# A one-core language-model tower: the last three output columns made from SBUF, more banks for the last down projections, filler matmuls near the start

## The chip, the core and the metric

The kernel runs on one NeuronCore of a Trainium2 chip. Its engines are TensorE (matmuls, PE in the profile; its weight loads are PEld), VectorE (DVE), ScalarE (ACT), GpSimd (POOL) and SyncE (SP), which here only issues transfers; 16 DMA engines move data between HBM and SBUF. Each engine runs its own instruction list in order and waits on semaphores. TensorE writes its products to PSUM, 128 partitions of eight banks. The metric is the time of one execution on the device in microseconds (us); the median of the runs counts.

## What is computed

The input x is 128 sequences of 128 token ids. The position of a token counts from the last separator, so every sequence position b (a column of the output) sees only rows 1 to b + 2 of a sinusoid table of 256 numbers a row. The rest is a transformer layer with a mixture of experts:

```
pos = j - last_sep + 2 (1 after padding);  h = table[pos]
h = h + out_proj(attention(layernorm(h)))       # 16 heads of 16, attention over the 128 sequences
scores = softmax(x @ router_w); topk_w, topk_idx = top_k(scores, 6)        # x = layernorm(h), 8 experts
y = sum_k topk_w * (silu(x @ w_gate) * (x @ w_up)) @ w_down  +  the same with the shared expert (width 256)
return h + y
```

Attention at column b runs between the 128 sequences, and two sequences with the same position have the same row there. So the kernel computes each distinct row once.

## The kernel before

**Compact rows.** Column b has b + 2 distinct rows (made even); over 128 columns that is 8448 rows, 66 tiles of 128 (T), or 22 chunks (c) of 384 rows, three tiles (t) each. Only at the end is each of the 128 x 128 output rows picked out of the compact ones.

**Start.** The table is normalised (VectorE, with GpSimd's power), transposed by TensorE (L411, L412), and projected to queries and keys (L421, once w_qk has landed) and values (L427; L429 for the one row left over). ScalarE copies queries and keys out with their bias (L680). Score matmuls (L441) of all heads fill eight banks; VectorE takes maxima (L855, L856), ScalarE the exponentials (L686). Four matmuls (L449) treat the row left over. Meanwhile VectorE and GpSimd compare positions with 1 to 128 and write one-hot matrices (`hots`, L837 and L1093) in 16 groups of eight columns. `HOT_POOL` and `HOT_DVE` say which engine makes which group. TensorE sums them into counts, how often each position occurs at each column, by matmuls with one output column (L464): groups 0 to 4, then the transposes of the exponentials (L470), then groups 5 to 15. The counts weight the softmax: its denominators are 16 matmuls (L483).

**Context.** For 16 groups of eight columns, TensorE forms the weighted values (L601), VectorE divides (L941), TensorE transposes (L496) and ScalarE stores the columns.

**Chunks.** The 22 chunks run one after the other, unrolled. In chunk c the loop over p = 0 to 4 handles two expert blocks (j = 2p, 2p + 1; the ninth and tenth blocks are the shared expert): `gate` and `up` (matmuls of 384 columns in three parts of high and low halves, L509 to L511), SiLU (ScalarE, L766), product (VectorE, L1015), the high half (ScalarE, L771) and the low half (GpSimd, L1162). The down projections lag by one p: `down(c, par, p - 1, t)` for the three tiles, six matmuls of 256 columns each, into bank 4 or 5 in turn. With U = 3p + t, down U waits until the add of U - 2 has emptied its bank; VectorE's adds are `add_experts` (L1027 and L1029 for routed experts, L1031 for the shared one). `after(engine, semaphore, n)` waits for a semaphore to reach n; `acc_done` counts the adds. While chunk c runs, the projection, normalisation and routing of chunk c + 1 are woven in, in banks 6 and 7 (`front_bank`); the last chunk has none of that.

**Output.** SyncE stores a finished chunk's rows to `compact_rows` in HBM (`store`, L382), GpSimd gathers from there, one indirect transfer per output column (`gather`, L1154), six columns per chunk, and SyncE writes them out (`write_out`, L387). Columns 125, 126 and 127 end in the last chunk, so they are gathered after it.

The lines of the end, as they stand before:

```
            store(NC - 1, 1)
            write_out(NC - 1, 1, REST, NB - REST)
```

The functions which the change touches follow, with the line numbers of the profile.

## Time and profile before

| | us |
|---|---|
| median of 3 runs | 934.67 (934.43 to 935.17) |
| the profiled execution | 934.01 |
| its span, first to last instruction | 932.0 |
| TensorE busy | 899.4 (97%) |
| VectorE busy | 712.3 (76%) |
| GpSimd busy | 563.8 (60%) |
| ScalarE busy | 329.7 (35%) |
| TensorE's share of the chain that ended last | 94% |

A line as L421 is a line of the program. A timeline row gives start, length, engine, line, operation, output and inputs with shapes, and in brackets how long the engine was idle before it and what released it.
### The profile page before, as it was taken

What the parts mean: (1) busy time and instruction counts of PE and PEld (TensorE: products, weight loads), DVE (VectorE), ACT (ScalarE), POOL (GpSimd) and SP (SyncE); (2) the same over time, 40 slices, a digit from 0 to 9 for tenths busy, and PEclk for the clock granted to TensorE, in tenths of its full rate; (3) what the DMA queues carried; (4) which work ended last, traced back from release to release, by engine and by line L of the source; (5) the groups of instructions that cost most, each with busy time, mean ns of one, the idle gap of its engine ahead of it and who ended that gap; (6) DMA issues with size and microseconds to landing.
All of it is one profiled execution on the core that took longest, in us unless ns stands there. A gap on an engine that the chain in (4) does not pass through costs nothing.

```text
span 932.0 us, 17832 instructions
## 1 busy us (share of the span) xinstructions
PE 899.4 (97%) x6290; PEld 874.6 (94%) x6290; DVE 712.3 (76%) x1737; ACT 329.7 (35%) x720; POOL 563.8 (60%) x602
## 2 busy tenths in 40 slices
PE   4999999999999999999999999999999999999993
PEld 3899989999999999999999999999999999999993
DVE  6576658778788788788788788788788788787772
ACT  3745742333333332332333323333333323323330
POOL 6597535466566666666666666665665666665552
PEclk9799999999999999999999999999999999999997
DMA  8900000012212212212212212212212212212212
GB/s 309 348 2 18 1 12 24 28 41 81 80 42 82 78 46 79 80 47 80 79 45 81 74 46 84 76 46 80 69 56 81 69 57 80 69 53 83 70 42 84
DMA packets 32060, 67.66 MB, mean 73 GB/s; under 512 B 4674, under 2 KB 22468, under 8 KB 31716
## 3 DMA queue, kind: packets, MB, share of 16 engines
q1 hardware_dynamic: 22516, 40.69, 11.8%
q0 software_dynamic: 9456, 25.83, 10.5%
q8 instruction: 51, 0.84, 0.4%
q14 instruction: 37, 0.30, 0.1%
HBM read 32.29 MB, written 34.21 MB: 71 GB/s over the span
## 4 chain that ended last, share of the span: by engine, by line
PE 94%; DVE 2%; DMA 1%; POOL 1%; issue 1%; ACT 0%; POOLq 0%; SPq 0%; DVEq 0%
PE psum L509 27%; PE psum L511 26%; PE psum L510 26%; PE psum L601 6%; PE psum L496 3%; PE psum L541 2%; DMA region<-in_w_qk 1%; PE psum L551 1%; PE psum L553 1%; PE psum L483 1%; PE psum L421 1%; PE psum L464 1%; PE psum L470 0%; DVE region L926 0%; DVE region L941 0%
## 5 line engine op out<-in xcount | busy, mean ns | idle before, releaser
L1162 POOL TENSOR_TENSOR hid_lo<-region,hid_hi 128x384 fp32r<-128x384 f32 x220 | 224.0, 1018 | 242.3 <-ACT hid_hi L771 241.6
L509 PE MATMUL psum<-xT_hi,wgu_hi 128*128 128x384 f32 x880 | 295.7, 336 | 0.0
L510 PE MATMUL psum<-xT_lo,wgu_hi 128*128 128x384 f32 x880 | 295.3, 336 | 0.0
L511 PE MATMUL psum<-xT_hi,wgu_lo 128*128 128x384 f32 x880 | 295.2, 335 | 0.0
L771 ACT ACTIVATE hid_hi<-region 128x384 fp32r<-128x384 f32 x220 | 115.6, 525 | 409.5 <-DVE region L1015 409.5
L509 PE MATMUL psum<-wdn_hi,hid_hi 128*128 128x256 f32 x660 | 192.3, 291 | 2.5 <-POOL hid_lo L1162 1.4
L511 PE MATMUL psum<-wdn_hi,hid_lo 128*128 128x256 f32 x660 | 185.8, 282 | 0.0
L510 PE MATMUL psum<-wdn_lo,hid_hi 128*128 128x256 f32 x660 | 185.6, 281 | 0.0
L509 PEld LDWEIGHTS psum<-xT_hi,wgu_hi 128*128 128x128 f32 x880 | 165.7, 188 | 0.3 <-ACT ctxT L741 0.3
L510 PEld LDWEIGHTS psum<-xT_lo,wgu_hi 128*128 128x128 f32 x880 | 165.7, 188 | 0.0
L511 PEld LDWEIGHTS psum<-xT_hi,wgu_lo 128*128 128x128 f32 x880 | 165.2, 188 | 0.0
L1015 DVE TENSOR_TENSOR region<-psum,region 128x384 f32<-128x384 f32 x220 | 122.0, 554 | 39.3 <-PE psum L511 35.8
L1154 POOL DMA_INDIRECT region<-compact_rows,out_idx x128 | 125.4, 980 | 40.4 <-POOL out_idx L1150 16.5
L766 ACT ACTIVATE region<-psum 128x384 f32<-128x384 f32 x220 | 107.5, 489 | 109.8 <-PE psum L511 109.8
L1027 DVE SCALAR_TENSOR_TENSOR region<-psum,small,region 128x256 f32<-128x256 f32 x264 | 125.6, 476 | 20.7 <-PE psum L511 18.2
L1029 DVE SCALAR_TENSOR_TENSOR region<-psum,small,region 128x256 f32<-128x256 f32 x264 | 127.8, 484 | 9.4
L509 PEld LDWEIGHTS psum<-wdn_hi,hid_hi 128*128 128x128 f32 x660 | 124.4, 188 | 11.0 <-issue 8.5
L510 PEld LDWEIGHTS psum<-wdn_lo,hid_hi 128*128 128x128 f32 x660 | 124.9, 189 | 0.0
L511 PEld LDWEIGHTS psum<-wdn_hi,hid_lo 128*128 128x128 f32 x660 | 124.8, 189 | 0.0
L1103 POOL DMA_INDIRECT region<-biased_rows,table_idx x66 | 66.3, 1005 | 24.4 <-POOL table_idx L1101 17.4
L918 DVE TENSOR_TENSOR xT_lo<-psum,xT_hi 128x256 fp32r<-128x256 f32 x66 | 27.8, 424 | 54.5 <-ACT xT_hi L754 54.4
L601 PE MATMUL psum<-region 128*128 128x128 f32 x512 | 66.7, 277 | 1.0 <-DVE small L932 0.8
(159 smaller groups left out, 1078.7 us busy)
## 6 DMA issues: line engine op xcount, KB each, us to landing
out<-region SPq DMA_DIRECT2D x20, 768.0 KB, 3.3
compact_rows<-keep SPq DMA_DIRECT2D x1, 8448.0 KB, 30.3
compact_rows<-region SPq DMA_DIRECT2D x22, 256.0 KB, 2.1
ctxT<-in_w_ffn SPq DMA_DIRECT2D x1, 4104.0 KB, 16.5
compact_rows<-region SPq DMA_DIRECT2D x22, 128.0 KB, 1.7
region<-compact_rows,out_idx POOLq DMA_INDIRECT x128, 3.3
region<-biased_rows,table_idx POOLq DMA_INDIRECT x66
region<-in_w_qk SPq DMA_DIRECT2D x1, 1024.0 KB, 7.9
```

Source lines behind the costliest of these rows:

```text
L509: mm(o, lhs[0], rhs[0], start=start, stop=False)
L510: mm(o, lhs[0], rhs[1], start=False, stop=False)
L511: return mm(o, lhs[1], rhs[0], start=False, stop=stop)
L601: last = mm(o, ET[:, h, :], cv[:, g % 2, :, h * HD:(h + 1) * HD], start=whole or i == 0, stop=whole or i == 3, skip_group_check=not whole)
L766: A(sg[:, j % 2, :], bank[2 * (j % 2)][:, 0:C], ACT.Silu).then_inc(silu_done, 1)
L771: A(hid_hi[:, (10 * par + j) % 4, :], hid[:, j % 2, :], ACT.Copy).then_inc(hhi_done, 1)
L1015: V.tensor_tensor(hid[:, j % 2, :], bank[2 * (j % 2) + 1][:, 0:C], sg[:, j % 2, :], ALU.mult).then_inc(hid_done, 1)
L1027: V.scalar_tensor_tensor(a, b[:, 0:D], w[:, 2 * p:2 * p + 1], a, ALU.mult, ALU.add).then_inc(acc_half, 1)
L1029: V.scalar_tensor_tensor(a, b[:, D:2 * D], w[:, 2 * p + 1:2 * p + 2], a, ALU.mult, ALU.add).then_inc(acc_done, 1)
L1103: G.indirect_dma_start(out=(emb_first if first_chunk(c) else emb[:, par])[:, t, :], out_offset=None, in_=biased_dram[:, :], in_offset=bass ...
L1154: G.indirect_dma_start(out=gath[:, par, i, :], out_offset=None, in_=rows_dram[:, :], in_offset=bass.IndirectOffsetOnAxis(ap=out_idx[:, par ...
L1162: G.tensor_tensor(hid_lo[:, slot, :], hid[:, j % 2, :], hid_hi[:, slot, :].bitcast(F32), ALU.subtract).then_inc(hlo_done, 1)
```

## The change

1. **Fillers.** `fill(n, o)` is n matmuls of a zero by a zero, both bf16 and broadcast, 512 columns wide, whose result nobody reads: 11 before the table's transposes (when GpSimd's clears are done), 14 after them, ahead of the wait for the weights, and 8 after the first pair of exponentials, ahead of L449.
2. **One-hot groups.** Group 15 goes from GpSimd to VectorE.
3. **Last down projections.** In the last chunk the downs U = 11 to 14 go to banks 6, 7, 4, 5. Those with U = 11 and 12 wait for no add, U = 13 and 14 for that of U - 4.
4. **The last three columns.** They draw on tiles T = 62 to 65; `PICKS` is the six pairs (125, 62), (125, 63), (126, 63), (126, 64), (127, 64), (127, 65). For each pair VectorE compares 1 to 128 with the shifted position into a one-hot matrix `pick` (last chunk, after p = 2; the shifts `pick_at` are made early, and `iota_again` is loaded in chunk 1). TensorE transposes the six (`turn_picks`, in p = 3), ScalarE copies them back in two operations ahead of its SiLU of p = 4. After the last down, `columns_picked` multiplies them with the finished tiles in SBUF, two matmuls per column into banks 0, 1 and 2, ScalarE copies each column out, and SyncE writes each by itself. The last chunk's store and the last three gathers are gone.

```diff
+NT = NC * CT
+PICKS = [(b, T) for b in range(REST, NB) for T in range(NT) if OFFSET[b] < (T + 1) * P and OFFSET[b + 1] > T * P]
+NL = NB - REST
...
-HOT_POOL = [0, 1, 2, NG - 1]
+HOT_POOL = [0, 1, 2]
...
+        iota_again = part(region, 9472, P)
+        pick = part(region, 9600, len(PICKS), P)
...
+        def down_bank(c, par, U):
+
+            if c == NC - 1 and U >= 11:
+                return bank[(6, 7, 4, 5)[U - 11]]
+            return bank[4 + (15 * par + U) % 2]
...
+                if c == 1:
+                    sp.dma_start(iota_again, consts[:, C_IOTA:C_IOTA + P]).then_inc(ld_iota, 16)
             every_chunk(chunk)
-            store(NC - 1, 1)
-            write_out(NC - 1, 1, REST, NB - REST)
+            for i in range(NL):
+                sp.wait_ge(column_sb, i + 1)
+                sp.dma_start(out[:, REST + i, :], gath[:, 1, i, :]).then_inc(column_out, 16)
             for par in range(2):
-                sp.wait_ge(gath_free[par], 16 + 16 * (NC // 2))
-                sp.wait_ge(stored_a[par], 16 * (NC // 2))
-                sp.wait_ge(stored_b[par], 16 * (NC // 2))
+                sp.wait_ge(gath_free[par], 16 + 16 * (NC // 2 - par))
+                sp.wait_ge(stored_a[par], 16 * (NC // 2 - par))
+                sp.wait_ge(stored_b[par], 16 * (NC // 2 - par))
+            sp.wait_ge(column_out, 16 * NL)
...
+            def fill(n, o):
+
+                w = o.shape[1]
+                for _ in range(n):
+                    mm(o, zero_bf.to_broadcast([P, P]), zero_bf.to_broadcast([P, w]), start=True, stop=True)
+
+            pe.wait_ge(zeroed, 2)
+            fill(11, bank[7])
...
+            fill(14, bank[7])
             pe.wait_ge(xnT_sb, 1)
...
+            pe.wait_ge(score_exp, 1)
+            fill(8, bank[0])
             pe.wait_ge(qd_ready, 1)
             pe.wait_ge(score_exp, 4)
...
             def down(c, par, p, t):
                 after(pe, hhi_done, 10 * c + 2 * p + 2)
                 after(pe, hlo_done, 10 * c + 2 * p + 2)
-                after(pe, acc_done, 15 * c + 3 * p + t - 1)
-                o = bank[4 + (15 * par + 3 * p + t) % 2]
+                U = 3 * p + t
+                if c < NC - 1 or U < 11:
+                    after(pe, acc_done, 15 * c + U - 1)
+                elif U < 13:
+                    pe.wait_ge(pick_sb, U - 10)
+                else:
+                    after(pe, acc_done, 15 * c + U - 3)
+                o = down_bank(c, par, U)
...
+            def turn_picks():
+                pe.wait_ge(pick_done, len(PICKS))
+                pe.wait_ge(lmax_done, NC)
+                for i in range(len(PICKS)):
+                    last = nc.tensor.transpose(bank[6 + i // 4][:, (i % 4) * P:(i % 4 + 1) * P], pick[:, i, :], ident)
+                    if i % 4 == 3 or i == len(PICKS) - 1:
+                        last.then_inc(pick_ps, 1)
+
+            def columns_picked():
+                pe.wait_ge(pick_sb, (len(PICKS) + 3) // 4)
+                pe.wait_ge(hid_done, FB * NC)
+                for b in range(REST, NB):
+                    mine = [(i, T) for i, (bb, T) in enumerate(PICKS) if bb == b]
+                    for n, (i, T) in enumerate(mine):
+                        c, t = T // CT, T % CT
+                        pe.wait_ge(acc_done, 15 * c + 12 + t + 1)
+                        last = mm(bank[b - REST][:, 0:D], pick[:, i, :], acc[:, c % 2, t, :], start=(n == 0), stop=(n == len(mine) - 1))
+                    last.then_inc(column_ps, 1)
...
+                    if last and p == 3:
+                        turn_picks()
                     back(2)
             for t in range(CT):
                 down(NC - 1, 1, 4, t)
+            columns_picked()
...
                 for p in range(5):
+                    if last and p == 4:
+                        for i in range((len(PICKS) + 3) // 4):
+                            n = min(4, len(PICKS) - 4 * i)
+                            act.wait_ge(pick_ps, i + 1)
+                            A(pick[:, 4 * i:4 * i + n, :].rearrange("p i s -> p (i s)"), bank[6 + i][:, 0:n * P], ACT.Copy).then_inc(pick_sb, 1)
                     silu(c, 2 * p)
                     hid_high(c, par, 2 * p)
...
+            act.wait_ge(gath_free[1], 16 + 16 * (NC // 2 - 1))
+            for i in range(NL):
+                act.wait_ge(column_ps, i + 1)
+                A(gath[:, 1, i, :], bank[i][:, 0:D], ACT.Copy).then_inc(column_sb, 1)
...
+            for i, (b, T) in enumerate(PICKS):
+                V.tensor_scalar(pick_at[:, i:i + 1], pos[:, b:b + 1], float(OFFSET[b] - T * P), None, ALU.add)
 
             for i in HOT_DVE[:7]:
                 hots(i)
...
-                b = bank[4 + (15 * par + U) % 2]
+                b = down_bank(c, par, U)
...
+                    if p == 2 and last:
+                        dve.wait_ge(ld_iota, 16)
+                        for i in range(len(PICKS)):
+                            V.tensor_scalar(pick[:, i, :], iota_again, pick_at[:, i:i + 1], None, ALU.is_equal).then_inc(pick_done, 1)
...
-            for i in range(NB - REST):
-                gather(NC - 1, 1, REST, NB - REST)(i)
```

TensorE, from the table's transposes to the row left over. Before:

```order
L412 MATMUL psum<-keep,region 128x2
L421 MATMUL psum<-region 128x130 [waits ld_w,xnT_sb]
...
L441 MATMUL psum<-region 128x129 [waits v_sb,qk_sb]
L441 MATMUL psum<-region 128x129 x7
L449 MATMUL psum<-region 16x129 [waits score_exp,qd_ready]
```

And now, with L430 for the fillers, L449 for the Q/K projection, L469 for the scores and L479 for the row left over:

```order
L430 MATMUL psum<-small 128x512 [waits zeroed]
L430 MATMUL psum<-small 128x512 x10
L438 MATMUL psum<-keep,region 128x128 [waits table_norm,ld_const]
...
L430 MATMUL psum<-small 128x512 x14
L449 MATMUL psum<-region 128x130 [waits ld_w,xnT_sb]
...
L469 MATMUL psum<-region 128x129 x7
L430 MATMUL psum<-small 128x512 [waits score_exp]
L430 MATMUL psum<-small 128x512 x7
L479 MATMUL psum<-region 16x129 [waits score_exp,qd_ready]
```

The fillers stand ahead of three of TensorE's waits; the real matmuls keep their order.

SyncE at the end of the program, before:

```order
L387 DMA out<-region 128x1280
L382 DMA compact_rows<-region 128x2x256
L382 DMA compact_rows<-region 128x256
L387 DMA out<-region 128x768
L123 UNCONDITIONAL_BRANCH
```

And now, where L402 is the output of the chunk before:

```order
L402 DMA out<-region 128x1280
L413 DMA out<-region 128x256 x3
L127 UNCONDITIONAL_BRANCH
```

Two stores and one output of three columns became three outputs of one column.

TensorE at the end now, where L541 closes the last down projection and L641 is `columns_picked`:

```order
L541 MATMUL psum<-wdn_hi,hid_lo 128x256
L641 MATMUL psum<-region 128x256 [waits acc_done,hid_done,pick_sb]
L641 MATMUL psum<-region 128x256 [waits acc_done] x5
L127 UNCONDITIONAL_BRANCH
```

Before, the program of TensorE ended behind that down projection.

## Rows read from the trace of the kernel before

**Rows 1.** The page: the granted clock in 40 slices, in tenths.

```profile
PEclk9799999999999999999999999999999999999997
```

**Rows 2.** TensorE, 5 to 42 us: start, us, line, operation, count, idle before.

```profile
5.85 0.45 PE L411 MATMUL psum<-keep,region 128*128 128x128 f32 x1 [5.85 <-DVE region L813]
...
10.94 5.96 PE L421 MATMUL psum<-region 128*128 128x130 f32 x32 [3.85 <-DMA region<-in_w_qk]
16.74 1.03 PE L427 MATMUL psum<-region 128*128 128x256 f32 x4
...
18.66 0.75 PE L441 MATMUL psum<-region 32*128 32x129 f32 x16
...
22.68 1.88 PE L449 MATMUL psum<-region 128*16 128x129 f32 x8 [2.27 <-ACT region L686]
24.49 0.29 PE L454 MATMUL psum<-small 128*128 128x128 bf16 x1
...
26.01 3.42 PE L470 MATMUL psum<-keep,region 128*128 128x128 f32 x16
...
29.62 4.22 PE L464 MATMUL psum<-small,ctxT 128*50 128x1 bf16 x88
...
34.38 6.15 PE L483 MATMUL psum<-vals,region 128*128 128x128 f32 x32 [0.44 <-DVE small L865]
```

**Rows 3.** Line L421 in two stretches: us, PE busy (rows), PEld, clock, DMA.

```profile
11.00:15.00 4.00, 4.00 (x19) 4.00 (x20) 1.00 1.02 394
15.40:16.60 1.20, 1.20 (x12) 1.20 (x12) 1.00 1.02 438
```

**Rows 4.** All engines in stretches: us, PE, PEld, DVE, ACT, POOL, clock, DMA.

```profile
18.80:22.10 3.30, 1.36 (x32) 1.00 (x32) 3.16 (x12) 1.86 (x7) 3.30 (x10) 1.00 0.87 353
...
25.70:28.90 3.20, 3.20 (x25) 3.19 (x23) 3.20 (x5) 2.48 (x5) 3.20 (x1) 0.50 1.08 379
29.10:32.30 3.20, 3.20 (x73) 2.94 (x71) 0.70 (x1) 3.20 (x5) 1.67 (x2) 1.00 1.09 387
```

**Rows 5.** ScalarE, 5 to 46 us: two copies out of PSUM and the score exponentials.

```profile
7.13 0.39 ACT L674 ACTIVATE region<-psum 128x260 f32<-128x260 f32 x1 [5.13 <-PE psum L412]
13.29 0.63 ACT L680 ACTIVATE region<-psum,region 128x130 f32<-128x130 f32 x2 [5.77 <-DMA region<-in_b_o]
...
20.24 4.55 ACT L686 ACTIVATE region<-psum,small 128x129 f32<-128x129 f32 x16 [2.67 <-DVE small L856]
```

**Rows 6.** VectorE, 9 to 31 us: one small comparison and the late one-hot groups.

```profile
9.51 0.22 DVE L827 TENSOR_SCALAR region<-region 128x128 f32<-128x128 f32 x1
...
24.98 4.83 DVE L837 TENSOR_TENSOR ctxT<-region 128x720 bf16<-128x720 f32 x5
```

**Rows 7.** GpSimd, 0 to 48 us: its last clear and its four one-hot groups.

```profile
1.11 0.31 POOL L1085 MEMSET region<- 128x256 f32 x1
...
10.81 19.97 POOL L1093 TENSOR_SCALAR ctxT<-region 128x10 bf16<-128x10 f32 x32 [5.87 <-DVE small L831]
```

**Rows 8.** TensorE at the end: last gate/up matmul, first and last down matmul.

```profile
911.25 0.33 PE L511 MATMUL psum<-xT_hi,wgu_lo 128*128 128x384 f32 x1
911.42 0.28 PE L509 MATMUL psum<-wdn_hi,hid_hi 128*128 128x256 f32 x1
...
917.00 0.28 PE L511 MATMUL psum<-wdn_hi,hid_lo 128*128 128x256 f32 x1
```

**Rows 9.** VectorE at the end: the last add.

```profile
917.32 0.42 DVE L1031 TENSOR_TENSOR region<-psum,region 128x256 f32<-128x256 f32 x1 [0.29 <-PE psum L511]
```

**Rows 10.** GpSimd at the end: the last low half.

```profile
912.87 1.01 POOL L1162 TENSOR_TENSOR hid_lo<-region,hid_hi 128x384 fp32r<-128x384 f32 x1 [1.06 <-ACT hid_hi L771]
```

**Rows 11.** SyncE at the end: the last output transfer.

```profile
926.23 0.34 SPq L387 DMA_DIRECT2D out<-region  x1
```

**Rows 12.** DMA issues of 900 to 932 us: KB each, median us to landing.

```profile
out<-region SPq DMA_DIRECT2D x1, 384.0 KB, 2.3
...
compact_rows<-region SPq DMA_DIRECT2D x1, 128.0 KB, 1.8
```

4 lines of the change are left out of this document (added).

## The prediction

> **What bounds the kernel now.** I read the page's chain and clock slices first [rows 1], then TensorE's timeline at the start, then stretches of it with the granted clock, then the last 20 us on every engine. The chain lies on TensorE for 94% of the span, and the clock digit is below 9 only in the second and the last slice. So the middle is a row of matmuls at full speed and nothing in the change touches it: what counts is what TensorE loses before about 42 us, and what comes after its last matmul.
>
> At the start the reader is to see two waits and a slow clock. TensorE is idle from the end of the table's transposes (7.13, when ScalarE's copy is released [rows 5]) to the landing of the Q/K weights at 10.94, and again for 2.27 us before 22.68, for the exponentials [rows 2]. In between and after, it runs at one of two levels, 1.2 or 2.4 GHz. L421 begins 19 rows in 4.0 us before 15 us and 12 rows, with the one under way, in 1.2 us after 15.4 [rows 3], 0.21 against 0.11 us apart; the clock column says 1.00 in both stretches because the records begin only with that rise, so the pace decides. The clock is 1.00 over 18.8 to 22.1, in which TensorE is busy 1.36 us, 0.50 over 25.7 to 28.9, and 1.00 again over 29.1 to 32.3 [rows 4]; the denominators L483 then need 6.15 us for 32 rows [rows 2], which at 0.11 would be 3.5.
>
> At the end the last down projection's last matmul begins at 917.00 [rows 8], the last add ends at 917.74 [rows 9], and then only rows are stored, gathered back by GpSimd and written out: the output transfer is issued at 926.23 [rows 11], lands about 2.3 later [rows 12], and the span ends 932.0 - 928.5 = 3.5 us after that.
>
> **The start, part by part.** Prices first. The fillers have 512 columns of bf16. The nearest rows are the 384-column matmuls, 911.25 to 911.42, 0.17 us apart at full clock [rows 8]: 0.17 x 512/384 = 0.23 us full, and 0.45 at half, by the ratio 0.21/0.11 of L421.
> The Trainium skill, page TensorE: Matmul & The Clock Gate, section on the 56 ns spacing, gives 0.427 us cold and 0.216 warm for 512 columns; 25 cold fillers would be 10.7 us by it and 11.3 by my estimate, so the fit before the weights is a little looser by the page.
>
> The first 11 begin at about 1.5, when GpSimd's last clear is done (1.11 + 0.31 [rows 7]) and the semaphore has come. How long does the clock take to rise? It rose 4.4 us after L421 began (10.94 to 15.4 [rows 2, 3]) and 3.0 us after the transposes L470 began (26.01 to 29.0 [rows 2, 4]). L483 needed 4.9: 32 rows in 6.1 us are 23 at 0.21 and 9 at 0.11. From 1.5 that is 4.5 to 6.4. At half clock all 11 take 5.0, to 6.5, when the transposes, 5.85 before [rows 2], could start: 0.6 late, with 3 us of idle behind them, so it costs nothing. They end at about 7.7. Fourteen more at 0.23 are 3.2: 10.9, just as the weights land. Cost of the 25: nothing, 0.3 at most. Their cover is the weight load; without it they would cost 8 us.
>
> L421 then runs 32 rows at 0.11, 3.6 us instead of 16.74 - 10.94 = 5.8 [rows 2]: **2.1 us** gained. ScalarE's copies out of it begin at 13.29, when their bias has landed, and are 0.63 for two [rows 5]; all eight are done at 15.8, so they don't hold L441, which starts at 18.66 - 2.1 = 16.55. VectorE's maxima and the exponentials follow: 20.24 becomes 18.1, and 4.55 us later [rows 5] all are done, 22.7.
>
> The 8 fillers start after the first pair of exponentials, at 18.7, and take 1.9, to 20.5; the fourth pair is done at 18.1 + 2.3 = 20.4. They hide in that wait, cost 0 to 0.1, and hold the clock through it. L449 then takes 1.0 instead of 24.49 - 22.68 = 1.8 (**0.8 gained**), L470 16 rows at 0.11 plus its start, 1.9, instead of 3.2 (**1.3**), and the first counts 0.1 less. So the second counts start at 29.62 - 4.3 = 25.3, and take 4.1: at full clock the last wide ones save 0 to 0.35, I take 0.15. The denominators start at 34.38 - 4.45 = 29.9.
>
> Moving the last one-hot group from GpSimd to VectorE: GpSimd's four groups end at 30.8 [rows 7]. Left there, the last would arrive after the counts of 25.3 to 28.9 need it. VectorE's five late groups take 4.83 from 24.98 [rows 6], now from about 22.5, 2.1 earlier by the maxima and 0.4 by L449; a sixth of 1024 elements adds some 1.2, to 28.5. The counts reach it at 25.3 + 3.6 = 28.9: covered by 0.4 us. The six comparisons' offsets, 128x1 operations, delay VectorE by under 1 us at 10.6, six us before L429 gives it its next input.
>
> During the counts of one column the clock, still 1.00 up to 32.3 [rows 4], fell before the denominators, and I expect that again. L483: all 32 rows at half would be 6.8 (0.7 lost), all at full 3.6 (2.5 gained), and a rise after 3.0 us as in L470 gives 14 x 0.21 + 18 x 0.11 = 5.0 (1.1 gained). Between no change and the last I take **0.5**. The start gains 4.45 + 0.5 = **5.0 us**, 3.5 to 7.3.
>
> **The end.** Six f32 transposes of the picks go into the last chunk's matmul stream: 6 x 0.11 = 0.7 us more. The six comparisons for them are 0.22 each [rows 6], 1.3 us of VectorE in a chunk without the next one's work; ScalarE's two copies fall into its waits. The last low half, 912.87 + 1.01 = 913.9 [rows 10], becomes 914.6. The six downs from 911.42 [rows 8] now start at 912.1, 0.7 each; with banks 6 and 7 the third and fourth no longer wait for adds, but the fourth (expert blocks 8 and 9) waits for the low half. It starts at 914.6, the fifth and sixth follow without a gap, and TensorE is done at 916.7 instead of 917.1. The last add ends at 917.3.
>
> The six picking matmuls are f32, 128x256: L427 has four rows for two such matmuls and leads to L441 1.9 us later with L429's four, 0.24 a row or less; at two rows each of 0.22, 0.43 us. Six are 2.6: from 916.7 to 919.3, so the last adds are not what ends last, TensorE is. Then ScalarE's copy of 128x256 (0.39 for 260 columns [rows 5]) with a hand-over of 0.2: 919.9. SyncE issues the last of three transfers at 920.0; a 128 KB one lands after 1.8, a 384 KB one after 2.3 [rows 12]. So 921.8 instead of 928.5: 6.7 gained; I take **6.6**, 5.9 to 7.3 (transfers queued behind one another; the picking matmuls overlapping more). Storing, gathering and GpSimd's issue leave the path entirely.
>
> **Sum.** 5.0 + 6.6 = 11.6 us. The profiled execution took 934.01 (span 932.0 plus 2.0 around it) and would take 922.4. The median of the runs is 0.66 above it, 934.67, so I forecast **923.1 us**. Bounds: 3.5 + 5.9 = 9.4 gives 925.3; 7.3 + 7.3 = 14.6 gives 920.1.
>
> **Rivals.** (1) *The clock falls between the fillers and the counts.* For it: between L427 and the third fill only narrow matmuls run (16 columns, then 32 rows), and after 1.36 busy us in 18.8 to 22.1 it had fallen before [rows 4]. Then the 8 fillers cost 3.6 instead of 1.9 and delay L449 by up to 1.9, and the gains of L449 and L470 (2.1) partly go: the start gains 1 to 3 and the time is 925 to 927, about 926.0. Against it: the fillers cover just that wait.
> (2) *Transposes don't keep the clock.* Then it drops ahead of L470, which keeps its 3.2 us: 923.1 + 1.3 = 924.4. Against it: L470 is all that ran from 26.01 to 29.0, and the clock rose at its end [rows 2, 4].
> The Trainium skill, same page, Part 4 (PE-mode transpose), says that transposes don't count as busy for the clock; this trace does not agree, by that rise after 3.0 us of them.
> (3) *The fillers don't do what they are for*: products of zeros leave the clock at half. Then 11 and 14 of them at 0.45 end at 14.0, L421 starts 3.1 late at its old pace, and the third fill costs up to 1.9: the start loses 4, 934.7 + 4 - 6.6 = 932.1. The rows of before have no zero matmul but one, so only the resemblance to other matmuls speaks against it.
> (4) *Slower than before*: each filler is dear, because its operands repeat one element. The only such matmul, L454 with 128 columns, has a length of 0.29 [rows 2], which for four times the columns is at most 1.16. At 1.16 the 25 end at 1.5 + 29.0 + 1.2 = 31.7, 20.8 late, and the 8 cost 7.5: 934.7 + 28.3 less the 4.9 and 6.6 gained is 951. It decides from 0.65 us per filler on (33 x 0.65 = 21.5, the slack of 10 and the gains of 11.5). Against it: most of those 0.29 us are latency, as in every matmul of these rows.
>
> **How the numbers follow.** The forecast's case (920.3 to 925.3) has 0.70, rival 1 0.16, rival 2 0.05, rival 3 0.05, rival 4 0.02, something on the scale of no change 0.02. The range 920.3 to 926.3 takes in the bounds and the likelier half of rival 1, over 8 in 10. A measurement of this kernel can tell about 0.2%, 1.9 us, from no change. All cases but the last two are faster by more: 0.96; within 0.02; slower 0.02.
>
> **What the new profile would show.** Right: L421 at 0.11 us a row from its first row and over by about 14.6; a clock of 1.00 from there to the counts; the denominators beginning at 29.9 and over at about 35.5; the first context matmul (L601) at 36.6 instead of 41.6; TensorE done with the downs 0.4 us earlier in relation to the last gate block, then twelve rows of picks, and the last output transfer issued 3 us after them at most. Wrong: L421 starting after 11.3; a stretch at 0.50 before 25 us; the counts waiting for VectorE's last one-hot group; a gap on TensorE between the last downs; or the column matmuls starting late for the adds.

## The result, and the profile after

| | forecast | measured |
|---|---|---|
| time after, median | 923.1 us (920.3 to 926.3) | 925.18 us (919.87, 924.5, 925.87, 927.64) |
| time before, same chip | – | 934.92 us (934.43 to 935.53) |
| ratio after / before | 0.988 | 0.9888, 95% interval 0.9844 to 0.9932 |
| profiled execution | 922.4 us | 919.87 us (span 918.1) |

The sign and the range hold, by 1.1 us at the upper end. But two things in this table don't fit the forecast's working. In this series the kernel before agrees with itself within 1.1 us and the changed one spreads over 7.8; and the profiled execution gained 14.1 us on that of before (934.01), while the median gained 9.7. So no single sum of steps describes this kernel. The trace of the fastest execution comes first, then what the slower ones did.

TensorE of the kernel after, 0 to 42 us, the rows that answer to [rows 2] (start, us, line, operation, count, idle before):

```profile
1.48 4.08 PE L430 MATMUL psum<-small 128*128 128x512 bf16 x11 [1.48 <-POOL region L1159]
...
6.64 3.23 PE L430 MATMUL psum<-small 128*128 128x512 bf16 x14
11.46 3.82 PE L449 MATMUL psum<-region 128*128 128x130 f32 x32 [1.58 <-DMA region<-in_w_qk]
...
19.51 1.69 PE L430 MATMUL psum<-small 128*128 128x512 bf16 x7 [0.72 <-ACT region L744]
21.13 1.06 PE L479 MATMUL psum<-region 128*16 128x129 f32 x8
...
23.63 1.97 PE L500 MATMUL psum<-keep,region 128*128 128x128 f32 x16
...
25.80 4.32 PE L494 MATMUL psum<-small,ctxT 128*50 128x1 bf16 x88
...
30.65 6.05 PE L513 MATMUL psum<-vals,region 128*128 128x128 f32 x32 [0.43 <-DVE small L935]
...
37.78 4.06 PE L656 MATMUL psum<-region 128*128 128x128 f32 x32 [0.76 <-DVE small L1002]
```

Line numbers have moved: L449 is L421 of before, L479 is L449, L494 is L464, L500 is L470, L513 is L483 and L656 is L601. The fillers are L430. The second 14 take 3.23 us, 0.23 each as costed, and the projection L449 has 32 rows in 3.8 us where it had 5.96 [rows 2]. It starts at 11.46, when its weights have landed, and not at 10.94 as before. The row left over (L479) and the transposes L500 run at the fast pace too. The denominators L513 do not: 6.05 us, against 6.15 before. TensorE reaches the first context matmul at 37.78 instead of 41.61, 3.8 us earlier; the forecast had 5.0.

VectorE and GpSimd of the same kernel in that stretch answer to [rows 6] and [rows 7]:

```profile
10.62 0.45 DVE L908 TENSOR_SCALAR small<-region 128x1 f32<-128x1 f32 x6
10.98 3.94 DVE L904 TENSOR_TENSOR ctxT<-region 128x272 bf16<-128x272 f32 x7
14.84 0.75 DVE L914 TENSOR_TENSOR region<-region 128x256 f32<-128x256 f32 x2
...
22.65 5.96 DVE L904 TENSOR_TENSOR ctxT<-region 128x720 bf16<-128x720 f32 x6
```

```profile
10.81 12.01 POOL L1167 TENSOR_SCALAR ctxT<-region 128x10 bf16<-128x10 f32 x24 [5.88 <-DVE small L898]
```

L908 is the new step: the shifts `pick_at` of the six comparisons. L904 builds one-hot groups on VectorE, seven early and six late; L914 adds the bias to the table; L1167 builds groups on GpSimd, now 24 small comparisons. GpSimd is done at 22.82, 0.17 us after VectorE's late groups began. That near touch turns out to be the kernel's hinge.

TensorE at the end (after [rows 8]), then ScalarE and SyncE (for [rows 11]):

```profile
907.77 0.28 PE L539 MATMUL psum<-wdn_hi,hid_hi 128*128 128x256 f32 x1
...
910.33 0.35 PE L539 MATMUL psum<-wdn_hi,hid_hi 128*128 128x256 f32 x1 [0.26 <-issue]
...
912.43 0.28 PE L541 MATMUL psum<-wdn_hi,hid_lo 128*128 128x256 f32 x1
912.55 2.75 PE L641 MATMUL psum<-region 128*128 128x256 f32 x12
```

```profile
913.67 0.38 ACT L861 ACTIVATE region<-psum 128x256 f32<-128x256 f32 x1 [4.54 <-PE psum L641]
...
915.34 0.38 ACT L861 ACTIVATE region<-psum 128x256 f32<-128x256 f32 x1 [0.48 <-PE psum L641]
```

```profile
914.09 2.00 SPq L413 DMA_DIRECT2D out<-region  x3
```

The six downs follow one another with one gap of 0.26 us, the picking matmuls start 4.78 us after the first down, and the last of three transfers is issued at 915.75. The span ends at 918.1, 10.3 us after the first down; before it was 932.0 - 911.42 = 20.6. So the end gave 10.3 us, of which the middle takes back 0.2 (from the first context matmul to the first of these downs 869.81 us before and 869.99 after, the six added transposes included). 3.8 - 0.2 + 10.3 = 13.9 is the difference of the spans. For the end, transposes included, that is 10.1; the forecast was 6.6.

### The profile page after: what moved, and what is told of

Its sections match the earlier page's. It is cut to its first block, busy times and chain, and to the rows that moved or that the text cites. A ratio compares the mean times of both kernels' runs of the same rounds, so it can differ in the third digit from the quotient of the medians.

```text
span 918.1 us, 17941 instructions
## 1 busy us (share of the span) xinstructions
PE 905.9 (99%) x6340; PEld 876.2 (95%) x6341; DVE 714.6 (78%) x1750; ACT 330.6 (36%) x725; POOL 553.4 (60%) x590
## 4 chain that ended last, share of the span: by engine, by line
PE 95%; DVE 1%; POOL 0%; issue 0%; ACT 0%; DVEq 0%; POOLq 0%
PE psum L539 27%; PE psum L540 27%; PE psum L541 27%; PE psum L656 6%; PE psum L526 3%; PE psum L571 2%; PE psum L581 1%; PE psum L583 1%; PE psum L513 1%; PE psum L494 1%; DVE region L996 0%; PE psum L641 0%; DVE region L1011 0%; POOL hid_lo L1236 0%; PE psum L500 0%
## 5 line engine op out<-in xcount | busy, mean ns | idle before, releaser
L541 PE MATMUL psum<-xT_hi,wgu_lo 128*128 128x384 f32 x880 | 295.2, 335 | 0.0
L541 PE MATMUL psum<-wdn_hi,hid_lo 128*128 128x256 f32 x660 | 185.8, 282 | 0.0
L541 PEld LDWEIGHTS psum<-xT_hi,wgu_lo 128*128 128x128 f32 x880 | 165.2, 188 | 0.0
L1228 POOL DMA_INDIRECT region<-compact_rows,out_idx x125 | 122.7, 982 | 33.3 <-POOL out_idx L1224 16.5
L541 PEld LDWEIGHTS psum<-wdn_hi,hid_lo 128*128 128x128 f32 x660 | 124.6, 189 | 0.0
L656 PE MATMUL psum<-region 128*128 128x128 f32 x512 | 66.7, 277 | 1.0 <-DVE small L1002 0.8
```

What stands on the lines that cost most here:

```text
L541: return mm(o, lhs[1], rhs[0], start=False, stop=stop)
L656: last = mm(o, ET[:, h, :], cv[:, g % 2, :, h * HD:(h + 1) * HD], start=whole or i == 0, stop=whole or i == 3, skip_group_check=not whole)
L1228: G.indirect_dma_start(out=gath[:, par, i, :], out_offset=None, in_=rows_dram[:, :], in_offset=bass.IndirectOffsetOnAxis(ap=out_idx[:, par ...
```

## The experiments

Medians are of the runs listed. The kernel before had medians of 934.11 to 934.52 us in these series, and each series of it spread over 2.6 to 3.9 us, so a spread of that size needs no cause of its own. A ratio, to the kernel before in the same series, stands with its 95% interval; where kernels of different series are compared below, their medians are only good to 1 or 2 us (the changed kernel's two medians are 925.18 and 926.77).

**Is the spread the kernel's own?** The changed kernel once more.

> The changed kernel once more, to learn how widely its executions spread: the four so far lie between 919.9 and 927.6 us, those of before between 934.4 and 935.5. Theory 1 (the clock's rise and fall near the start falls differently on the fillers in each execution): the spread stays some 5 us or more, median 923 to 926, and a profile of another execution shows other places of the clock's steps before 40 us than 4.6, 28.5 and 35.3 us of the profile after. Theory 2 (the four were chance, the usual one is the profiled one): most executions within 1 us of 920.

Measured: 926.77 us (923.57, 924.36, 926.77, 927.05, 927.14), ratio 0.9915 (0.9899 to 0.9932). Neither theory fits well: the median lies above both, and above the forecast's range, and this series spreads over 3.6 us, no more than the kernel before beside it. But 920 is clearly not the usual case. The profiled execution was the 923.57. Its TensorE, then VectorE and GpSimd:

```profile
10.64 3.82 PE L449 MATMUL psum<-region 128*128 128x130 f32 x32
...
21.46 0.54 PE L494 MATMUL psum<-small,ctxT 128*10 128x1 bf16 x16
25.76 0.98 PE L494 MATMUL psum<-small,ctxT 128*26 128x1 bf16 x24 [3.75 <-POOL ctxT L1167]
26.67 3.68 PE L500 MATMUL psum<-keep,region 128*128 128x128 f32 x16
...
35.16 5.20 PE L513 MATMUL psum<-vals,region 128*128 128x128 f32 x32 [0.44 <-DVE small L935]
...
41.44 3.73 PE L656 MATMUL psum<-region 128*128 128x128 f32 x29 [0.76 <-DVE small L1002]
```

```profile
21.81 5.98 DVE L904 TENSOR_TENSOR ctxT<-region 128x720 bf16<-128x720 f32 x6
```

```profile
10.74 14.96 POOL L1167 TENSOR_SCALAR ctxT<-region 128x10 bf16<-128x10 f32 x24 [5.87 <-DVE small L898]
```

Here the weights had landed 0.8 us earlier, so TensorE and the score maxima were 0.8 us earlier, and VectorE began its late groups at 21.81. GpSimd was not done. Its last two comparisons, 0.34 us long when alone, began at 21.95 and 23.70 and took 1.77 and 2.00 us. TensorE, with 16 of 40 counts done, waited 3.75 us for them, the clock fell to half at 24.4 within that wait, and L656 starts at 41.44: all but 0.2 us of the start's gain is gone, because the weights came *early*. Two more executions with this start were profiled, those with a gather and a memset at the end below: L449's counterpart began at 10.63 and 10.92, and both met. Only the one that began at 11.46 did not.

The granted clock of that stretch shows the meeting in one row (us, PE, PEld, DVE, ACT, POOL, clock, DMA), VectorE and GpSimd both busy throughout and three comparisons touched in 3.8 us:

```profile
21.90:25.70 3.80, 0.10 (x5) 0.01 (x1) 3.80 (x5) 2.01 (x5) 3.80 (x3) 0.83 1.05 369
```

**What are the fillers worth?** All 33 taken out of the changed kernel.

```diff
-            pe.wait_ge(zeroed, 2)
-            fill(11, bank[7])
...
-            fill(14, bank[7])
...
-            pe.wait_ge(score_exp, 1)
-            fill(8, bank[0])
```

> The changed kernel without its 33 fillers (the picks, the banks and the moved one-hot group stay). Theory 1 (fillers bring both the gain at the start and the spread): 934.9 less what the end brings alone. By my sum that is 6.6, 928.3; by the two profiles, in which the stretch from the last gate/up matmul to the end of the span is 10.1 us after and 20.4 before, less 0.6 for the transposes, it is 9.7 to 10.2, 925. The spread is that of before, about 1 us. Rival (the end brings the spread): the spread stays at 5 us or more without the fillers.

Measured: 923.21 us (921.64, 922.87, 923.54, 923.72), ratio 0.9877 (0.986 to 0.9894). That is below both sums of theory 1 (928.3 and 925), and 3.6 us *faster* than the changed kernel in the same series; the spread is 2.1 us. TensorE (L446, L474 and L651 are L449, L479 and L656 of the changed kernel) and GpSimd:

```profile
10.75 5.98 PE L446 MATMUL psum<-region 128*128 128x130 f32 x32 [3.77 <-DMA region<-in_w_qk]
...
22.44 1.88 PE L474 MATMUL psum<-region 128*16 128x129 f32 x8 [2.20 <-ACT region L739]
...
41.42 3.84 PE L651 MATMUL psum<-region 128*128 128x128 f32 x30 [0.76 <-DVE small L997]
```

```profile
10.70 11.79 POOL L1162 TENSOR_SCALAR ctxT<-region 128x10 bf16<-128x10 f32 x24 [5.87 <-DVE small L893]
```

VectorE:

```profile
24.75 5.96 DVE L899 TENSOR_TENSOR ctxT<-region 128x720 bf16<-128x720 f32 x6
```

TensorE's start is that of before to 0.2 us, so the gain, 11 us by the medians and 10.3 by the spans, comes from the end alone. And with the slow start VectorE's late groups begin at 24.75, 2.3 us after GpSimd is done: nothing meets. The fillers bring VectorE forward into GpSimd's work. In the kernel as changed they cost more than they give in most executions; only the one of 919.87 was faster than all without them.

**The start alone.** The kernel before with the fillers and the last one-hot group on VectorE; no picking, and so no L908.

```diff
-HOT_POOL = [0, 1, 2, NG - 1]
+HOT_POOL = [0, 1, 2]
...
+            pe.wait_ge(zeroed, 2)
+            fill(11, bank[7])
...
+            fill(14, bank[7])
...
+            pe.wait_ge(score_exp, 1)
+            fill(8, bank[0])
```

> The kernel before with the 33 fillers and the one-hot group 15 on VectorE, its old end kept. Theory 1: faster than before by 3 to 5 us in the median (930 to 932), with the wide spread, some executions hardly faster than before. Rival: the spread comes from the end, so this one spreads by 1 us and sits at 931. By the profile after, in which the first context matmul starts 3.8 us earlier, the likeliest is 931.

Measured: 928.57 us, ratio 0.9957 (0.9935 to 0.998), ten of twelve runs between 927.07 and 928.71 and two at 936.07 and 938.04. The ten are faster than theory 1's 930 to 932, and lie close together. GpSimd, then VectorE's late groups:

```profile
10.87 10.65 POOL L1104 TENSOR_SCALAR ctxT<-region 128x10 bf16<-128x10 f32 x24 [5.87 <-DVE small L842]
```

```profile
21.67 5.97 DVE L848 TENSOR_TENSOR ctxT<-region 128x720 bf16<-128x720 f32 x6
```

The same 24 comparisons take 10.65 us and are done at 21.52, 0.15 us before VectorE starts its late groups. The median gains 5.7 us, 0.7 more than forecast for the start. The two late executions are slower than the kernel before; no trace shows them, so that they are the meeting is only likely. Between this kernel and the changed one only L908 touches the order at 10.6. Single comparisons of GpSimd from the traces (start in us, length in ns):

```
start_only   10.872 780   11.642 1026   12.647 1325   13.951 1107   15.039 440
picks_late   10.810 779   11.579 1026   12.584 1325   13.888 1107   14.976 438
after        10.806 338   11.126 4644   15.750 308    16.037 311
again        10.745 333   11.064 4651   15.694 307    15.980 308    ...  21.950 1774   23.699 2004
```

Where VectorE's early groups are under way when GpSimd begins, GpSimd's comparisons take 0.4 to 1.3 us, and five are through by 15.5. Where L908 holds VectorE back until 10.98, GpSimd gets one comparison in, and the second ends only at 15.77, behind all seven early groups and the two L914, which end at 15.59. By 15.8 it has done two instead of six, and all 24 take 1.2 us longer (12.01 us against 10.82). (picks_late is described below.)

The Trainium skill, page SBUF — State Buffer, section Who interferes with whom, says that a VectorE instruction with two inputs from SBUF contends with a GpSimd instruction that reads SBUF, and that issue order decides which of the two is blocked. This trace agrees that they contend and that order decides; but the 4.64 us are eight times one VectorE group (3.94 us for seven), so GpSimd was held up here by a series, not by one instruction.

**What ended the span before?** The changed kernel with one useless gather on GpSimd, issued after the last add; it reads rows that nothing uses.

```diff
+            pool.wait_ge(gath_free[0], 16 + 16 * (NC // 2))
+            pool.wait_ge(acc_done, 15 * NC)
+            G.indirect_dma_start(out=gath[:, 0, 5, :], out_offset=None, in_=rows_dram[:, :],
+                                 in_offset=bass.IndirectOffsetOnAxis(ap=out_idx[:, 0, 0:1], axis=0)).then_inc(spare, 16)
```

> The changed kernel with one spare indirect gather on GpSimd, issued after the last add into a buffer that nobody uses, and waited for by SyncE. In the trace of before, GpSimd's DRAIN at the end of its program ended 7.8 us after its last gather had been issued, 3 us after the output had landed, and released the closing barrier; after, it ended 7.6 us after its last work. Theory A (that drain takes a fixed time of 7.6 to 7.8 us behind GpSimd's last work, and set the end of the kernel before): the gather is issued at about 0.5 us behind the last add, ends 1.0 later, the drain ends some 8 us after that, and the span ends about 4 us later than without it, though the output lands as early. Rival B (what ends the span is the landing of the output and SyncE): the span ends within 1 us of where it does without the spare gather.

Measured: 933.79 us, one execution, span 932.0. Of the 13.9 us over the changed kernel's profile 9.2 are not the gather's: the first context matmul started at 46.97 instead of 37.78, by the meeting (its last three comparisons took 1.78, 2.00 and 2.26 us). The other 4.7 are the end, as theory A had it (about 4). What SyncE waited for after 900 us (in all, times, longest):

```profile
SPq L127 <- PEq L127: 4.3, 1, 4.3
SPq L419 <- DMA out<-region: 1.9, 1, 1.9
```

The output had landed and SyncE was done at 927.63; then it waited 4.3 us at the closing barrier, 4.0 more than in the changed kernel. The view names TensorE's queue (PEq) for that wait, but the last to reach the barrier was GpSimd: its closing drain (the DRAIN instruction at the end of its program) ended only at 931.76, 7.7 us after the gather's issue.

**Is it the gather, or any work?** A memset of 128x2 in its place, also useless.

```diff
+            pool.wait_ge(acc_done, 15 * NC)
+            G.memset(ones2, 1.0)
```

> The changed kernel with one 128x2 memset on GpSimd after the last add, and no gather there. In the run late_gather, GpSimd's DRAIN ended 7.7 us after the spare gather's issue had ended, 4.1 us after SyncE was done. Theory A1 (that time runs from GpSimd's last work of any kind): the drain ends 7.6 to 7.8 us after the memset, that is some 8 us after the last add, and the span ends 3 us after SyncE's last wait. Theory A2 (it runs from the last indirect gather, 904.9 in the profile after): the span ends within 0.5 us of SyncE's last wait, as without the memset.

Measured: 932.75 us, span 931.0. GpSimd at the end, and SyncE's waits:

```profile
922.94 0.10 POOL L1255 MEMSET small<- 128x2 f32 x1 [3.01 <-DVE region L1101]
```

```profile
SPq L127 <- PEq L127: 3.4, 1, 3.4
```

A memset of 0.10 us puts 3.1 us into the barrier (3.4 against 0.3 in the changed kernel). So it is not the gather: theory A1 holds, for work as small as this. From the traces, in us:

```
kernel        GpSimd's last work ends   its drain ends   after     SyncE done
before                        923.93           931.77     7.8          928.93
after                         910.23           917.85     7.6          917.77
late_gather                   924.08           931.76     7.7          927.63
late_memset                   923.04           930.73     7.7          927.48
picks_late                    909.06           916.68     7.6          916.61
```

The kernel before thus ended by the drain behind its last gather and not by its output; its SyncE waited at the same barrier:

```profile
SPq L123 <- PEq L123: 3.0, 1, 3.0
```

Both executions also show the meeting. TensorE of the memset kernel:

```profile
28.68 0.98 PE L494 MATMUL psum<-small,ctxT 128*26 128x1 bf16 x24 [6.37 <-POOL ctxT L1167]
```

**Keeping the two apart, first way.** One more one-hot group from GpSimd to VectorE's early ones.

```diff
-HOT_POOL = [0, 1, 2]
+HOT_POOL = [0, 1]
...
-            for i in HOT_DVE[:7]:
+            for i in HOT_DVE[:8]:
...
-            for i in HOT_DVE[7:]:
+            for i in HOT_DVE[8:]:
```

> The changed kernel with one-hot group 2 moved as well from GpSimd to VectorE's early share (GpSimd makes groups 0 and 1 only). In the profile of the run named again, GpSimd's last two comparisons began at 21.95 and took 1.8 and 2.0 us instead of 0.34, because VectorE's late one-hot groups had begun at 21.81, and TensorE's counts, begun at 21.46, led to the transposes only at 26.67 instead of about 22.7. Theory 1 (this meeting of GpSimd and VectorE costs the changed kernel its gain in most executions and makes its spread): GpSimd is done before 20 us, the transposes of the exponentials start at 22.5 to 23.0, the denominators at 29 to 30, the median is 918 to 921, and the spread under 3 us. Rival (the place of the clock's steps makes the spread): the median stays at 924 to 927 with a spread of 4 us or more.

Measured: 918.32 us (917.39 to 919.77), ratio 0.9828 (0.981 to 0.9846). GpSimd:

```profile
10.80 9.75 POOL L1167 TENSOR_SCALAR ctxT<-region 128x10 bf16<-128x10 f32 x16 [5.87 <-DVE small L898]
```

VectorE and TensorE:

```profile
22.38 5.96 DVE L904 TENSOR_TENSOR ctxT<-region 128x720 bf16<-128x720 f32 x6
```

```profile
37.42 4.06 PE L656 MATMUL psum<-region 128*128 128x128 f32 x32 [0.76 <-DVE small L1002]
```

GpSimd is done at 20.55, 1.8 us before VectorE's late groups (22.38). Its second comparison still takes 4.9 us, but it has 16 to do and not 24. The first context matmul starts at 37.42, 4.2 us earlier than before, though the slowest of the five was profiled. The median is where theory 1 had it, 16.2 us under the kernel before in its own series, where the changed kernel had been 9.7 and 7.5 under it.

**The third fill, where nothing meets.** The same without the 8 fillers ahead of the row left over and the transposes. (Here L477 is L479 of the changed kernel, L498 is L500 and L511 is L513.)

```diff
-            pe.wait_ge(score_exp, 1)
-            fill(8, bank[0])
```

> The same as the run named two, without the 8 fillers ahead of L449 (the other 25 stay). Theory 1 (they keep the clock through the wait for the exponentials): the clock falls between 18 and 25 us, L449 and the transposes run at about 0.21 us a row, 1.5 to 2.5 us slower than two. Rival (the 25 alone do it, the third fill is idle work): within 0.5 us of two.

Measured: 921.57 us (921.23 to 923.12), ratio 0.9868 (0.9846 to 0.989).

```profile
20.59 1.88 PE L477 MATMUL psum<-region 128*16 128x129 f32 x8 [2.20 <-ACT region L742]
...
23.92 3.48 PE L498 MATMUL psum<-keep,region 128*128 128x128 f32 x16
...
32.29 6.21 PE L511 MATMUL psum<-vals,region 128*128 128x128 f32 x32 [0.43 <-DVE small L933]
```

The clock falls at 20.2, L477 takes 1.88 instead of 1.06 and the transposes 3.48 instead of 1.97, nearly as in [rows 2]. Eight zero matmuls in a wait of TensorE's are worth 3.3 us by the medians and 2.2 by the first context matmuls of the two traces (39.59 against 37.42); expected were 1.5 to 2.5.

**Keeping them apart, second way.** The group stays on GpSimd, and the six index operations go behind the early groups and the biased table's operations.

```diff
-            for i, (b, T) in enumerate(PICKS):
-                V.tensor_scalar(pick_at[:, i:i + 1], pos[:, b:b + 1], float(OFFSET[b] - T * P), None, ALU.add)
-
             for i in HOT_DVE[:7]:
...
+            for i, (b, T) in enumerate(PICKS):
+                V.tensor_scalar(pick_at[:, i:i + 1], pos[:, b:b + 1], float(OFFSET[b] - T * P), None, ALU.add)
```

> The changed kernel with the six 128x1 operations for the picks' offsets moved behind VectorE's early one-hot groups and the biased table. In the profile of start_only, which doesn't have them, GpSimd's 24 comparisons took 10.65 us and ended 0.15 us before VectorE's late groups began; in the profiles with them GpSimd's second comparison lasted 4.65 us, through all of VectorE's early groups, and the 24 took 12.0 us or more. Theory (they shift where GpSimd's and VectorE's comparisons meet, and cost GpSimd the 1.3 us that it lacks): GpSimd ends near 21.5, most executions give 920 to 922, a few 927 to 930 where the two still meet. Rival (they don't matter): the median stays at 925 to 927.

Measured: 918.02 us (917.7 to 918.95), ratio 0.9827 (0.9809 to 0.9845).

```profile
10.81 10.82 POOL L1167 TENSOR_SCALAR ctxT<-region 128x10 bf16<-128x10 f32 x24 [5.87 <-DVE small L898]
```

```profile
21.47 5.96 DVE L904 TENSOR_TENSOR ctxT<-region 128x720 bf16<-128x720 f32 x6
```

Six operations of 0.45 us together, moved back by 4.5 us, bring the median to 16.5 us under the kernel before in its series, from 9.7 and 7.5; the theory had expected less, 920 to 922 us. This is the plainest proof of the cause: nothing was removed. The first context matmul starts at 36.62. The margin is thin, though. GpSimd ends at 21.63, 0.16 us into the late groups, with only its last comparison under way. The kernel with the start alone had such a margin too, and two of its twelve executions took over 936 us; the five executions here can't rule out a rare one of that kind.

**Both ways together.**

```diff
-HOT_POOL = [0, 1, 2]
+HOT_POOL = [0, 1]
```

> Both mends of the meeting at once: one-hot group 2 on VectorE, as in two, and the picks' offsets moved behind the early groups, as in picks_late. Each alone gave 918.3 and 918.0 us with spreads of 2.4 and 1.3. Theory (each alone already takes the meeting away, so nothing is left for the second): 917.5 to 918.5. Rival (group 2 on VectorE costs something by its own): 918.5 to 919.

Measured: 918.52 us (917.59 to 918.94), ratio 0.9825 (0.9812 to 0.9839). Nothing beyond either, to some 0.5 us; 918.52 lies where the theory's range ends and the rival's begins, so whether the moved group costs a few tenths of its own stays open. It does leave the widest gap: GpSimd ends at 19.2, 2.3 us before VectorE's late groups.

**The last group back on GpSimd**, in the version with the late indices.

```diff
-HOT_POOL = [0, 1, 2]
+HOT_POOL = [0, 1, 2, NG - 1]
```

> picks_late with one-hot group 15 given back to GpSimd, as before the change. Theory (the group's move is needed once the counts come earlier): GpSimd starts its eight wide comparisons near 21.6, VectorE's late groups begin at 21.5 and hold up one of them for 5 us, as in before, so the group is done at about 30, the counts' last group waits 1 to 2.5 us for it, and the median is 1 to 2.5 us over picks_late. Rival (the counts arrive later anyway): within 0.5 us of picks_late.

Measured: 920.28 us (919.61 to 921.1), ratio 0.9847 (0.9831 to 0.9863), 2.3 us slower than with the indices moved alone.

```profile
24.85 3.52 PE L494 MATMUL psum<-small,ctxT 128*50 128x1 bf16 x80
30.70 0.37 PE L494 MATMUL psum<-small,ctxT 128*128 128x1 bf16 x8 [2.33 <-POOL ctxT L1167]
```

TensorE waits 2.33 us for the last eight comparisons, which end at 30.65: the move of this group was needed, as the forecast said.

**The two added banks.** The down projections back in banks 4 and 5, in the same version.

```diff
-            if c == NC - 1 and U >= 11:
-                return bank[(6, 7, 4, 5)[U - 11]]
...
+                after(pe, acc_done, 15 * c + U - 1)
```

> picks_late with the last down projections back in banks 4 and 5, each waiting for the add of the one two before. By my sum the banks let TensorE be done 0.7 + 0.4 us earlier in relation to the last gate block: in before, from the last gate/up matmul to the last down 5.75 us, in after 4.66. Theory: TensorE ends last, so this kernel is 0.8 to 1.1 us slower than picks_late. Rival (GpSimd's drain, 7.6 us behind its last low half, ends the span within 0.1 us of SyncE and doesn't move): the loss is the same or smaller, since the drain is covered; a loss of under 0.3 us would show that the drain is the bound.

Measured: 918.31 us (918.18 to 919.4), ratio 0.983 (0.9817 to 0.9844), 0.3 us over the version with the banks.

```profile
909.57 0.36 PE L537 MATMUL psum<-wdn_hi,hid_hi 128*128 128x256 f32 x1 [0.28 <-DVE region L1092]
...
911.08 1.68 PE L634 MATMUL psum<-region 128*128 128x256 f32 x7
```

The downs wait for adds again, and from the start of GpSimd's last low half to the first picking matmul 4.26 us pass instead of 3.33. The profiles say 0.9 us, as expected (0.8 to 1.1), the medians 0.3 with spreads of 1.2: a small gain, its size open. The rival, that GpSimd's drain covers the loss, is out: that drain ended at 915.43, and SyncE only at 916.29 of a span of 916.5.

**Fillers where TensorE does not wait.** In the version with the late indices, one filler after each of the last seven count groups, to hold the clock for the denominators.

```diff
+                    if i >= 9:
+                        fill(1, bank[0])
```

> The edit: the version with the picks' index operations moved behind the offsets' bf16 copy, and after each count group from the tenth on one zero matmul of 128x512 into the bank of the fillers, 7 in all, in a place where TensorE waits for nothing. Theory (fillers pay only where TensorE waits): at 0.22 us each they cost 7 x 0.22 = 1.5 us in the counts. If they hold the clock at 1.0 through the counts, the denominators take about 3.6 us instead of some 6.2, which gives 2.5 us back, and the time is 917.0 to 917.5. Rival: the clock falls in the counts all the same, nothing is given back, and the time is 919.5.

Measured: 917.56, 917.6, 921.83, 921.97 and 922.0 us; median 921.83, ratio 0.9843 (0.982 to 0.9867). Two outcomes: two executions just above the theory's 917.0 to 917.5, and three over 2 us above the rival's 919.5. The first two have a mean clock of 1.00 and the others of 0.994. The profile is of the 922.0:

```profile
26.84 0.38 PE L430 MATMUL psum<-small 128*128 128x512 bf16 x1
...
27.42 0.59 PE L430 MATMUL psum<-small 128*128 128x512 bf16 x1
...
32.59 6.22 PE L515 MATMUL psum<-vals,region 128*128 128x128 f32 x32 [0.44 <-DVE small L937]
```

The clock fell at 27.4, before the fillers had come far. From there each costs more: the next matmul starts 0.38 us after a filler's start (27.42 to 27.80) instead of 0.21 (26.84 to 27.05). The counts are over at 31.98 instead of 28.49, and nothing is given back: the denominators take 6.22 us. The other two executions, by their mean clock the ones in which it held, are 0.4 us under the median of the version with the late indices, which is within that kernel's spread. What decides between the two is open.

The fastest versions keep the two engines apart: 918.02 us with the indices moved, 918.32 with the group moved, 918.52 with both, 1.7% under the kernel before (ratios 0.9825 to 0.9828) and 0.8 to 0.9% under the changed one.

## Why the prediction was right, and where it was not

The time fell into the range and on the right side, but that was partly luck, because two misses cancel: the end gave 3.5 us more than forecast (10.1 against 6.6), and the start 3.8 us in the best execution, 0.2 in the next one traced and less than nothing in the two with late work on GpSimd. The repeat's median, 926.77, lies outside the range.

**Right: the fillers' price and what they do.** 25 of them hid under the weight load, the clock rose at 4.6 (forecast 4.5 to 6.4; between 4.4 and 7.3 over all traces with them), L449 took 3.65 us from its first row to the next line's (3.6), the row left over and the transposes ran fast. The clock stayed up to 28.5. Rival 1 (it falls between the fillers and the counts) did not happen where nothing met; in the meeting it fell at 24.4, but for a wait on GpSimd that no rival had. Rival 2 did not happen: L500 took 1.97 us. Its premise is less settled than the forecast had it. Near the end of the transposes the clock rose in three kernels, at 29.0 before [rows 4], at 27.1 without the third fill (transposes from 23.92) and at 28.9 without any filler (from 25.77). But in each TensorE had been busy for some 3 us with other matmuls just ahead of them, and in the kernel with the late gather the same 16 transposes, from 28.88 on and behind 24 counts of 0.9 us, were followed by no rise until 44.6. The Trainium skill, page TensorE: Matmul & The Clock Gate, Part 4 (PE-mode transpose), says that transposes don't count as busy for the clock as other matmuls do. The first three rises speak against it, the last trace doesn't, and no run here decides. Rivals 3 and 4 are out by L430's 0.23 us and the early rise.

**Right once nothing meets: the start's 5.0 us (3.5 to 7.3).** The first context matmul then starts at 37.42 with the group moved, 36.62 with the indices moved, 36.46 with both, 35.49 with the old banks and 35.38 in the kernel with the start alone, 4.2 to 6.2 us before the 41.61 of the kernel before; their projections began at 11.20 to 10.34, against 10.94, so up to 0.6 us of the largest gains is an earlier landing of the weights. In the changed kernel's best execution 3.8 came, though L449, L479 and L500 gave their terms: the weights landed 0.5 us later than before, for which the forecast had no term (it calls a start after 11.3 a sign of being wrong), the second counts gave 0.2 us less than forecast, and the denominators 0.4.

**Wrong: the step "The six comparisons' offsets, 128x1 operations, delay VectorE by under 1 us at 10.6, six us before L429 gives it its next input."** The operations take 0.45 us, and VectorE had the slack, as said. What the step left out is the other engine: these operations change which of VectorE and GpSimd is first at 10.8, and GpSimd's second comparison grows from 1.03 to 4.64 us. GpSimd ends 1.2 us later, while the fillers bring VectorE's late groups 2.3 to 3.3 us forward (24.98 before, 22.65 and 21.81 after, 21.67 with the start alone). Whether they meet is then a matter of tenths of a microsecond, and of when the weights land. The rows held the warning: over 25.7 to 28.9 GpSimd is busy for 3.20 us with a single comparison [rows 4]. Alone, one of groups 0 to 2 takes 0.31 to 0.36 us and one of the wider group 15 takes 0.60, so the 32 comparisons would be some 13 us and were 19.97 [rows 7]. I read the group's length and did not ask where the other 7 us came from. Moving the six operations took the loss away (918.02 against 925.18 and 926.77).

**Wrong: "the span ends 932.0 - 928.5 = 3.5 us after that".** The landing and the span's end stood side by side, and I took one for the cause of the other. Before, GpSimd's closing drain ended 7.8 us after its last gather had been issued, at 931.77, and the span 0.2 us later. With the gather gone GpSimd's last work is the last low half at 910.23, its drain ends at 917.85, and SyncE is done at 917.77: both end together now. The issue of the last output was right to 0.1 us (forecast 920.0 - 912.1 = 7.9 us after the first down, measured 915.75 - 907.77 = 8.0). From there to the end of the span the forecast kept 1.8 + 3.5 = 5.3 us, and 2.3 passed. These 3.0 us are most of the 3.5 by which the end was off; the other 0.5 is the middle, where the six transposes and all else cost 0.2 us and not 0.7.

**Mis-sized: the denominators' 0.5 us.** 6.05 against 6.15 us, 0.1. The expected rise after 3.0 us did not come; it came at 35.3, 4.7 us in. In the other traces they took 5.20 to 6.72 us, by where the clock's steps fell, so this term has an uncertainty of about 1.5 us that a forecast can only keep as a bound.

**Small terms.** The move of the last one-hot group to VectorE is right: without it 2.3 us are lost. The late groups take 5.96 us for six, a sixth being 1.13 (1.2 forecast). The two banks give 0.3 to 0.9 us. The 0.26 us gap at the fourth down is the wait for the low half that the working foresaw, though its list of signs calls any gap there wrong. That list also has TensorE done only 0.4 us earlier after the last gate block; the working has 0.4 + 0.7 = 1.1, and 0.9 was measured (from the first down to the last matmul's start 5.58 us before, 4.66 after).

## What to carry to other kernels

Before you speed up one stage, ask which engines it brings together: two engines that each have slack can still stop each other, and an instruction that takes several times the length of its like alone is the sign of it in the rows. Look what GpSimd does last: in every kernel here its closing drain ended 7.6 to 7.8 us after that, and where the output had landed sooner, it ended the kernel. Zero matmuls in a wait of TensorE's cost nothing themselves and held the clock (2.2 to 3.3 us for eight); put where TensorE does not wait, they won 0.4 us at most or lost 4.

## What was not expected of the hardware

- GpSimd's closing drain ended 7.6 to 7.8 us after its last work in all five kernels of the table, after a 128x384 low half, a gather's issue or a memset of 128x2 alike.
- A GpSimd comparison that takes 0.31 us alone took 4.64 us beside VectorE's seven back-to-back groups and the two L914, all with two SBUF inputs, and one of 0.34 us took 6.2 beside the late groups (from 22.14 on, in the memset kernel).
- With weights that landed 0.8 us earlier the same kernel was 3.7 us slower (923.57 against 919.87).
